# Router logits taken from channels through the output projection, and the routing of a token tile done one step sooner

**Trace summary.** The page is one execution under the profiler, slowest core; times in us unless marked ns, Lnnn a source line. Parts: engine busy times, 40 slices in busy tenths (PEclk is TensorE's granted clock), DMA queues, the critical chain, the costliest instruction groups (busy, mean ns, idle before and its releaser), DMA issues.

```text
span 219.0 us, 3891 instructions
## 1 busy us (share of the span) xinstructions
PE 186.1 (85%) x1207; PEld 161.9 (74%) x1207; DVE 169.1 (77%) x504; ACT 116.7 (53%) x292; POOL 114.6 (52%) x127
## 2 busy tenths in 40 slices
PE   7979978998999999995874796999999999999200
PEld 4657865987877778884753685999999999999200
DVE  7699988999999999999953503776865866876744
ACT  3675746969698796948075103815616427325100
POOL 8144370627859393966844740064654735757700
PEclk9999999999999999999985599999999999999955
DMA  3899950000000000000010113342633615239657
GB/s 101 263 364 350 406 217 1 0 3 26 22 28 12 23 18 26 27 24 24 12 39 27 61 40 122 108 133 70 203 81 125 196 33 192 79 103 336 171 202 260
DMA packets 17475, 24.81 MB, mean 113 GB/s; under 512 B 2472, under 2 KB 9648, under 8 KB 17456
## 3 DMA queue, kind: packets, MB, share of 16 engines
q1 hardware_dynamic: 14320, 19.30, 27.3%
q0 software_dynamic: 2304, 4.24, 5.6%
q10 hardware_dynamic: 832, 1.05, 1.3%
HBM read 12.44 MB, written 12.66 MB: 115 GB/s over the span
## 4 chain that ended last, share of the span: by engine, by line
PE 46%; issue 16%; DVE 16%; POOL 7%; ACT 6%; DMA 6%; POOLq 1%; DVEq 0%; SPq 0%; ACTq 0%
PE bank L1337 15%; PE wide L1308 11%; PE wide L1180 5%; DVE state L794 4%; DVE wide L781 3%; POOL slots L357 3%; PE bank L1295 2%; POOL qs L336 2%; DMA own_in<-own 2%; PE bank L1153 2%; DMA own<-y,tags 2%; PE wide L1195 1%; PE bank L1139 1%; DMA xe<-slots 1%; PE wide L1320 1%
## 5 line engine op out<-in xcount | busy, mean ns | idle before, releaser
L397 POOL DMA_INDIRECT pairs<-y,tags x30 | 29.1, 971 | 34.5 <-DVE y L1030 29.4
L357 POOL DMA_INDIRECT slots<-rows,slot x32 | 31.6, 987 | 29.6 <-DVE slot L896 18.3
L336 POOL TENSOR_TENSOR qs<-state,qT 128x512 f32<-128x512 f32 x24 | 30.8, 1283 | 16.8 <-DVE state L794 16.5
L794 DVE TENSOR_TENSOR_SCAN state<-decay,wide 128x512 f32<-128x512 f32 x32 | 38.8, 1211 | 0.3
L1337 PE MATMUL bank<-w,h 128*128 128x128 f32 x320 | 37.3, 275 | 0.2 <-DVE h L1005 0.2
L1337 PEld LDWEIGHTS bank<-w,h 128*128 128x128 f32 x320 | 36.7, 192 | 0.4 <-DVE h L1005 0.4
L1180 PE MATMUL wide<-qs,pick 128*128 128x256 f32 x128 | 32.2, 384 | 1.9 <-POOL qs L336 1.9
L1180 PEld LDWEIGHTS wide<-qs,pick 128*128 128x128 f32 x128 | 23.1, 190 | 9.4 <-POOL qs L336 4.0
L622 ACT CAST x_hi<-bank 128x384 fp32r<-128x384 f32 (+1 forms) x16 | 6.7, 426 | 36.0 <-PE bank L1295 36.0
L998 DVE TENSOR_TENSOR h<-h_relu 128x640 f32<-128x640 f32 x28 | 23.0, 822 | 3.3 <-ACT h_relu L635 2.9
L781 DVE TENSOR_TENSOR wide<-wide,kT 128x512 f32<-128x512 f32 x32 | 21.9, 685 | 0.8
(11 more groups left out here) (158 smaller groups left out, 418.0 us busy)
## 6 DMA issues: line engine op xcount, KB each, us to landing
slots<-empty_rows SPq DMA_DIRECT2D x8, 325.0 KB, 7.0
xe<-slots SPq DMA_DIRECT2D x8, 325.0 KB, 3.1
w<-L_ffn_c_fc SPq DMA_DIRECT2D x8, 256.0 KB, 3.4
w<-L_ffn_c_proj SPq DMA_DIRECT2D x8, 256.0 KB, 3.6
pair_in<-pairs SPq DMA_DIRECT2D x4, 512.0 KB, 5.4
pairs<-zero_rows SPq DMA_DIRECT2D x6, 320.0 KB, 6.2
own<-zero_rows SPq DMA_DIRECT2D x6, 320.0 KB, 5.7
own_in<-own SPq DMA_DIRECT2D x6, 256.0 KB, 4.1
```

The lines of the kernel that those rows point to most:

```text
L336: nc.gpsimd.tensor_tensor(qs[:, j % 2, :].rearrange("p (e t) -> p e t", e=2), state[:, j % 2, :].rearrange("p (e t) -> p e t", e=2), qT[:, ...
L357: nc.gpsimd.indirect_dma_start(out=slots, out_offset=bass.IndirectOffsetOnAxis(ap=slot[:, q, t, c:c + 1].bitcast(u32), axis=0), in_=rows[: ...
L397: nc.gpsimd.indirect_dma_start(out=table, out_offset=bass.IndirectOffsetOnAxis(ap=tags[:, b, j, 1:2].bitcast(u32), axis=0), in_=y[:, b, j, ...
L794: nc.vector.tensor_tensor_scan(state[:, j % 2, :], decay[:, b, :], VE[j % 2], 0.0, ALU.mult, ALU.add).then_inc(S["scan_done"], 1)
```

**Timings so far.**

| what | value |
|---|---|
| time, median of 3 (lowest to highest) | 221.47 us (220.43 to 223.94) |
| the profiled execution, its own time | 220.9 us |
| span of that execution in the trace | 219.0 us |
| VectorE (DVE) busy | 169.1 us, 77% |
| TensorE (PE) busy | 186.1 us, 85% |
| ScalarE (ACT) busy | 116.7 us, 53% |
| GpSimd (POOL) busy | 114.6 us, 52% |
| chain that ended last: PE, issue, DVE | 46%, 16%, 16% |
| the same, POOL, ACT, DMA | 7%, 6%, 6% |
| scatters of token rows (L357) | 32, 987 ns each |

**Task.**

```
def _layernorm(x, axis=-1, eps=1e-05):
    m = jnp.mean(x, axis=axis, keepdims=True)
    v = jnp.var(x, axis=axis, keepdims=True)
    return (x - m) / jnp.sqrt(v + eps)

# attention, 16 heads of 8 channels, on xn = layernorm(x)
q, k, v, g = rmsnorm(xn @ Wq), rmsnorm(xn @ Wk), rmsnorm(xn @ Wv), xn @ Wg
gt = log_sigmoid(xn @ Wgt) / 16
o = rmsnorm(gated_recurrence(q, k, v, gt))       # S_t = exp(gt)*S_(t-1) + k_t^T v_t ; o_t = q_t S_t
x = x + (silu(g) * o) @ Wo                       # called x1 in the kernel

# experts, on xf = layernorm(x1)
logits = xf @ w_g.T                              # (2048, 8)
top_logits, top_idx = top_k(logits, 2)
router_probs = softmax(top_logits)
rank = place of the (choice, token) pair within its expert ; valid = rank < 640
buf[top_idx, rank] = xf
h = square(relu(buf @ c_fc)) ; expert_out = h @ c_proj
out = x1 + sum(expert_out[top_idx, rank] * router_probs * valid)
```

**Change tried.**

- `xall` and `x1` get 8 more columns per token tile, for logits. For each sequence TensorE multiplies the normed input with the centred router (`x_logits`), ScalarE scales the result by the token's deviation and writes it beside the input (`scale_logits`). `Wo` times the centred router stands beside `Wo` (`wo_x`). One matmul with the identity (`residual`, 272 columns) and two of 136 columns (`project_o`) then give `x1` and its logits together.
- The transpose of the normed rows, its copy and the logits after it are gone. The best two are taken from the logits of `x1` unscaled; the exponential of their gap takes the scale of the second layernorm.
- Best, index and one-hot of a sequence come one step sooner, right after its `x1`; count, place and slot number follow in the next step, ahead of the last `key_value`. GpSimd does its two reads of the state in a row and then four scatters in a row.
- Last sequence: the product of output and silu is made while the norm is still being worked out (`silu_o`, `gate_last`), the residual matmul goes ahead of the last `reduce`, the norm's sum goes to another bank, VectorE makes the first of the two normed rows, and two pairs of warming matmuls are put into the drain.
- Two VectorE operations with two constants become operations with a tensor (`one`, `drop`).
- Once, ahead of the loop and in step 0: the centred router (`mean_router`), a transpose of `Wo`, its product with the router, and four small copies.
- `log_norms`, the sum of the logarithms, stays on VectorE.

```
+            def deviations(a, z):
+                act.wait_ge(S["ln1_rs"], 6 if z <= GROUPS[2][1] else 10)
+                nc.scalar.activation(ln1_std[:, a:z], ln1_log[:, a:z], ACT.Exp, scale=0.5).then_inc(S["std_ready"], 1)
+
+            def scale_logits(q):
+                act.wait_ge(S["xlg_ps"], q + 1)
+                act.wait_ge(S["std_ready"], 1 if q * TT < GROUPS[2][1] else 2)
+                for t in range(TT):
+                    nc.scalar.activation(logits_of(xall, q, t), XLG[:, t * EXPERTS:(t + 1) * EXPERTS], ACT.Copy,
+                                         scale=ln1_std[:, q * TT + t:q * TT + t + 1]).then_inc(S["xlg_ready"], 1)
...
             def exp_gap(q):
-                act.wait_ge(S["top"], q * 2 + 1)
+                act.wait_ge(S["gap_ready"], q + 1)
+                act.wait_ge(S["ln2"], q * 2 + 2)
                 for t in range(TT):
-                    nc.scalar.activation(e_gap[:, t:t + 1], top[:, t, 0:1], ACT.Exp, bias=top[:, t, 1:2],
-                                         scale=-1.0).then_inc(S["egap"], 1)
+                    nc.scalar.activation(e_gap[:, t:t + 1], gap[:, t:t + 1], ACT.Exp,
+                                         scale=ln2_rstd[:, t:t + 1]).then_inc(S["egap"], 1)
...
+                if s == SEQS - 1:
+                    exp_gap(s - 1)
+                    normed_rows(s - 1, o, 1)
...
                 if s == SEQS - 1:
                     square_o(s, b)
-                if within(s - 1, SEQS):
+                if within(s - 1, SEQS - 1):
                     normed_rows(s - 1, o, 0)
+                if s == SEQS:
+                    exp_gap(s - 1)
...
-                if within(s - 1, SEQS):
-                    copy_xn2(s - 1)
```

GpSimd's order in a step:

```
                 if within(s, SEQS):
                     read_out(s, b, 1)
-                if within(s - 3, SEQS):
-                    dispatch(s - 3, o, 0, 0)
-                if within(s, SEQS):
                     read_out(s, b, 2)
-                if within(s - 3, SEQS):
-                    dispatch(s - 3, o, 1, 0)
                 if within(s - 2, SEQS):
                     dispatch(s - 2, b, 0, 1)
                     dispatch(s - 2, b, 1, 1)
+                    dispatch(s - 2, b, 0, 0)
+                    dispatch(s - 2, b, 1, 0)
```

VectorE's order in a step, and after the last step:

```
+            def silu_o(q, b):
+                dve.wait_ge(S["osq_ready"], q + 1)
+                dve.wait_ge(S["silu_ready"], q + 1)
+                dve.wait_ge(S["y_ready"], q)
+                nc.vector.tensor_tensor(r_silu[:, :], OT[b][:, 0:T], silu[:, b, :], ALU.mult).then_inc(S["osilu_ready"], 1)
+
+            def gate_last(q):
+                dve.wait_ge(S["osilu_ready"], 1)
                 dve.wait_ge(S["r_o"], q * 2 + 2)
+                dve.wait_ge(S["x1_ps"], q)
+                nc.vector.tensor_tensor(yT[:, :], r_silu[:, :], r_o[:, :], ALU.mult).then_inc(S["y_ready"], 1)
...
-                if within(s - 2, SEQS):
-                    best(s - 2)
                 if within(s, SEQS):
                     scan(s, b, 1)
+                    key_value(s, b, 2)
                 if within(s - 2, SEQS):
-                    best_index(s - 2)
-                if within(s, SEQS):
-                    key_value(s, b, 2)
+                    sum_of_two(s - 2)
                 if within(s - 1, SEQS):
                     gate_o(s - 1, o)
+                if within(s - 2, SEQS):
+                    chance(s - 2)
+                    own_place(s - 2)
                 if s == 1:
                     first_stats(4)
                 if within(s, SEQS):
                     scan(s, b, 2)
                 if within(s - 2, SEQS):
-                    one_hot(s - 2)
+                    places(s - 2)
                 if within(s, SEQS):
                     key_value(s, b, 3)
+                    scan(s, b, 3)
                 if within(s, SEQS):
-                    scan(s, b, 3)
                     read_out_last(s, b)
                 if within(s - 1, SEQS):
                     second_stats(s - 1)
-                if within(s - 2, SEQS):
-                    sum_of_two(s - 2)
-                    own_place(s - 2)
+                    best(s - 1)
+                    second_mean(s - 1)
                 if within(s - 1, SEQS):
-                    second_mean(s - 1)
-                if within(s - 2, SEQS):
-                    add_hot(s - 2)
-                    chance(s - 2)
+                    best_index(s - 1)
+                    gap_of_two(s - 1)
...
                 if within(s - 1, SEQS):
+                    one_hot(s - 1)
                     second_shift(s - 1)
-                if within(s - 2, SEQS):
-                    places(s - 2)
+                    add_hot(s - 1)
...
             q = SEQS - 1
-            norm_gate(q, q % 2)
-            gate_o(q, q % 2)
-            best(q - 1)
-            best_index(q - 1)
-            one_hot(q - 1)
+            sum_of_two(q - 1)
+            silu_o(q, q % 2)
+            own_place(q - 1)
+            chance(q - 1)
+            places(q - 1)
+            gate_last(q)
             second_stats(q)
             second_mean(q)
-            sum_of_two(q - 1)
-            own_place(q - 1)
-            add_hot(q - 1)
-            chance(q - 1)
-            second_shift(q)
-            places(q - 1)
             best(q)
             best_index(q)
+            gap_of_two(q)
             one_hot(q)
+            second_shift(q)
+            normed_rows(q)
+            add_hot(q)
             sum_of_two(q)
-            add_hot(q)
+            own_place(q)
             chance(q)
-            own_place(q)
             places(q)
```

TensorE:

```
+            def residual(q):
+                if q == SEQS - 1:
+                    pe.wait_ge(S["x1_ready"], q)
+                if q == 0:
+                    pe.wait_ge(S["w_o"], 16)
+                    pe.wait_ge(S["wlg_ready"], 2)
+                pe.wait_ge(S["xlg_ready"], (q + 1) * TT)
+                nc.tensor.matmul(wide_bank(q)[:, 0:WX], ident[:, :], xall[:, q, :], start=True, stop=False)
+
+            def project_o(q):
                 pe.wait_ge(S["y_ready"], q + 1)
+                if q < SEQS - 1:
+                    residual(q)
                 for t in range(TT):
-                    nc.tensor.matmul(OT[b][:, t * C:(t + 1) * C], ident[:, :], xall[:, q * TT + t, :], start=True, stop=False)
-                    last = nc.tensor.matmul(OT[b][:, t * C:(t + 1) * C], yT[:, t:T:TT], wo_s[:, :], start=False, stop=True)
+                    at = t * (C + EXPERTS)
+                    last = nc.tensor.matmul(wide_bank(q)[:, at:at + C + EXPERTS], yT[:, t:T:TT],
+                                            wo_x[:, t * EXPERTS:t * EXPERTS + C + EXPERTS], start=False, stop=(t == TT - 1))
                 last.then_inc(S["x1_ps"], 1)
...
                     reduce(s, b, 2)
+                    if s == SEQS - 1:
+                        residual(s)
+                        keep_warm(WARM_DRAIN, FA)
                     reduce(s, b, 3)
...
                 if s == SEQS - 1:
+                    count(s - 1)
+                if within(s, SEQS):
                     mean_o(s, b)
-                if within(s - 1, SEQS):
-                    transpose_xn2(s - 1, o)
-                if within(s, SEQS - 1):
-                    mean_o(s, b)
-                if within(s - 1, SEQS):
-                    logits(s - 1)
+                if s == SEQS - 1:
+                    keep_warm(WARM_DRAIN, FA)
```

More of the change, by code:

```diff
@@ L21 @@
 OUT_ROWS = N + CAP
-WARM_START, WARM = 4, 18
+WX = TT * C + 2 * EXPERTS
+WARM_START, WARM_DRAIN, WARM = 4, 2, 18
 CLEAR = TOP_K * N // P * C
@@ L69, in preln_gla_moe @@
         eps_o = sb("eps_o", [P, 1])
-        wq_s, wk_s, wv_s, wg_s, wo_s = (sb(n, [P, C]) for n in ("wq_s", "wk_s", "wv_s", "wg_s", "wo_s"))
+        wq_s, wk_s, wv_s, wg_s = (sb(n, [P, C]) for n in ("wq_s", "wk_s", "wv_s", "wg_s"))
         wgt_s = sb("wgt_s", [P, HEADS])
@@ L83, in preln_gla_moe @@
         ln1_shift = sb("ln1_shift", [P, SEQS * TT])
+        ln1_std = sb("ln1_std", [P, SEQS * TT])
         xn = sb("xn", [P, TT, C])
@@ L128, in preln_gla_moe @@
         off = sb("off", [P, TT, TOP_K])
+        drop = sb("drop", [P, TT, TOP_K])
+        one = sb("one", [P, TT])
         slot_f = sb("slot_f", [P, TT, TOP_K])
@@ L159, in preln_gla_moe, with tile_of, x_of, x1_of @@
         HP = [wide[:, 0:2, 0:HALF], wide[:, 2:4, 0:HALF]]
+        XLG, WLG = TA[:, T:T + TT * EXPERTS], TA[:, C:C + EXPERTS]
+        def tile_of(n):
+            return slice(EXPERTS + n % TT * C, EXPERTS + (n % TT + 1) * C)
+        def x_of(n):
+            return xall[:, n // TT, tile_of(n)]
+        def x1_of(n):
+            return x1[:, n // TT, tile_of(n)]
+        def logits_of(both, q, t):
+            at = 0 if t == 0 else WX - EXPERTS
+            return both[:, q, at:at + EXPERTS]
+        def x1_part(g):
+            return x1[:, g * PART // TT:(g + 1) * PART // TT, EXPERTS:EXPERTS + TT * C]
+        def sum_part(table):
```

(128 more changed lines are left out.)

78 lines of the change are left out of this document (42 added, 36 removed).

**Estimate beforehand.** VectorE was taken to bound the middle of the attention part, so the gain had to come from the drain: 4.6 us sooner, less 0.5 us at the start and some tenths in the loop, about 4 us: 217.5 us, range 215.0 to 220.5.

**Outcome.** Run time went up by 3.3%.

The changed kernel took 227.98 us (median of 4 runs, 227.35 to 229.36) against 221.09 us for the kernel before (median of 4, 220.43 to 223.94): 1.033 times as long, 95% interval 1.026 to 1.040. It is slower, and the forecast was 217.5 us.

The account below looks back on a forecast made before the run.

Parts of the forecast that it names:

- The change takes nothing from VectorE there and adds one small subtraction a step, so the loop stays the same or loses some tenths.: Middle of the attention part, VectorE busy 11.79 us of 12: loop time unchanged or some tenths of a microsecond longer.
- ScalarE's extra copies in step 0 cost about 0.5 us.: Start of the loop, step 0: added ScalarE copies were to cost about 0.5 us in all.
- The drain becomes 4.6 us shorter, with the last scatter near 123.4 us.: Drain, experts waiting for the last scatter: it starts near 123.4 us instead of 128.03, landing and load unchanged.
- the expected lateness of about 1 us: Drain, sequence 7: its square, at 110.10 us before, was to come about 1 us later, behind new ScalarE work.
- `x1` was expected half a microsecond sooner: Drain, sequence 7: product made ahead and residual taken off give back some 1.5 us; `x1` near 115.2 instead of 115.71.
- From `x1` to the slot numbers, put at 3.7 us instead of 7.7: Drain, sequence 7: without shift, rows, transpose, copy and logits this takes 3.7 us, so slots at about 119 us.
- The strongest way to the other side: a low TensorE clock at the start of the experts, and half a microsecond of ScalarE work a step, about 226 us.: Experts' start at clock 0.57 loses some 5 us, ScalarE half a microsecond each step; slower by over 2%: chance 0.05.

**Why the prediction was wrong.**

**The main cause of the measured outcome.** In the loop over the sequences, where VectorE sets the pace, the change put two tiny VectorE operations (`e_sum`, 128x2, behind the third `key_value`, and `off`, 128x4, behind the third scan) under GpSimd's products of the state, 1.28 us each. In 5 of the 8 sequences `e_sum` begins inside such a product, in 6 of 8 `off` does, and each then lasts until the product has ended. In the mean of 8 executions `e_sum` went from 0.149 to 0.793 us and `off` from 0.162 to 0.962, together 11.5 us of the 12.0 us that VectorE's busy time grew by. With only `e_sum` and the block of slot arithmetic that holds `off` moved to places where GpSimd multiplies nothing, and all the rest of the change kept, the kernel took 215.2 us against 227.98 (the kernel before, timed beside it, took 219.31), and VectorE's busy time was back at 169.1 us. With the operands of before put back and the places of the change kept it took 228.53 us; with the new operands in the kernel before it took 219.74. So it is the place that costs, and not the operands.

The Trainium skill bears on this: SBUF — State Buffer, Who interferes with whom, says that a VectorE instruction with two SBUF inputs contends with a GpSimd instruction that reads SBUF, that `tensor_scalar` can contend in a mode that uses both ports, and that the one that comes second "fully blocks". This case's traces agree: in both forms the operation ends 0.01 to 0.03 us after GpSimd's product. That the cause is a shared port rather than something else that the two engines share is the Trainium skill's statement; the runs show the blocking, and that it goes with the place.

**"The change takes nothing from VectorE there and adds one small subtraction a step, so the loop stays the same or loses some tenths."** This is the step that failed. It counted VectorE's operations and took it that each would cost what it had cost before, 0.15 to 0.16 us for these two. The operations were indeed nearly the same ones; their neighbours on GpSimd were not. From VectorE's first product of the state to its last, seven steps, it took 12.7 us more (99.47 for 86.79). The trace of before had what was needed: `e_sum` at 72.08 us and `off` at 73.79 us stand in a gap of GpSimd's products from 70.53 to 77.32 us, and the diff takes both out of that gap.

**"ScalarE's extra copies in step 0 cost about 0.5 us."** No such cost is seen: the first VectorE product of the state came at 20.66 us in the changed kernel, at 21.40 in the kernel before, and at 20.66 in the kernel before with only the new operands, so the 0.74 us between the first two is no gain of the change either. With the two waits gone the seven steps took 87.07 us, 0.28 more than before, and that holds everything else that the change adds to the loop.

**"The drain becomes 4.6 us shorter, with the last scatter near 123.4 us."** The mechanism was right. From VectorE's last product of the state to the experts' first matmul it took 24.99 us before and 21.54 after, 3.45 less. With the two operations moved it took 20.45, which is 4.54 less, and the last scatter stood at 123.37 us instead of 128.03. The size is less sure than it looks, because the drain of before is not the same in every execution: in the kernel before with only the new operands it took 24.00 us, at a granted clock of 0.79 (112 to 128 us) where the profiled execution of before had 0.57. Measured from there the moved kernel's drain is 3.55 us shorter. With the two operations moved the chain of waits (start us, us, what) ends the drain with these rows:

```profile
123.37 2.29 DMA slots<-rows,slot
...
125.74 2.64 DMA xe<-slots
```

In the changed kernel itself the same chain stood 13 us later. These are rows of its drain, of the timeline and then of the chain of waits:

```profile
123.31 0.36 ACT L561 ACTIVATE o_sq<-wide 128x256 f32<-128x256 f32 x1
...
125.17 1.91 PE L1177 MATMUL bank<-spare,mean_all 128*128 128x256 f32 x4
...
126.90 1.06 PE L1287 MATMUL wide<-wo_x,yT 128*128 128x136 f32 x4
...
128.00 0.39 ACT L577 COPY x<-wide 128x272 f32<-128x272 f32 x1 [1.67 <-PE wide L1287]
...
131.59 0.16 DVE L981 TENSOR_TENSOR slot<-slot_f,off 128x4 int32<-128x4 f32 x1
...
132.53 0.97 POOL L395 DMA_INDIRECT slots<-rows,slot  x1 [1.89 <-DVE slot L981]
```

```profile
136.37 2.29 DMA slots<-rows,slot
...
138.73 2.90 DMA xe<-slots
```

The square of the last sequence came 3.2 us after VectorE's last product (120.13 to 123.31), against 1.9 us before (108.19 to 110.10): the expected lateness of about 1 us was 1.3. `x1` was expected half a microsecond sooner. Counted from VectorE's last product it came after 7.52 us before and 7.87 in the changed kernel; with the two operations moved after 7.04, but in the kernel before with only the new operands after 6.63. That `x1` comes sooner is thus not shown; the gain of the drain lies behind it. From `x1` to the slot numbers, put at 3.7 us instead of 7.7, it took 3.75 (128.00 to 131.75).

The drain with the two operations moved is 1.1 us shorter than the changed kernel's, and the two traces show where. From the first matmul of the norm's sum to its logarithm it took 1.17 us against 1.68, from the projection to the copy of `x1` 0.78 against 1.10, and the load of `xe` 2.64 against 2.90. In these two stretches of TensorE the granted clock was 1.00 in both with the operations moved (111.5 to 112.8 and 114.2 to 115.1 us), and 0.65 and 0.67 in the changed kernel (123.7 to 125.4 and 126.9 to 128.0 us). Why the clock fell in the one and not in the other was not tried. The warming matmuls put into the drain, between the two stretches, took 1.91 us in the changed kernel, from 125.17, and 1.03 in the other. In both kernels the projection began 0.06 us after `yT` had ended, at 126.90 and at 114.24, so they did not hold its start.

**"The strongest way to the other side: a low TensorE clock at the start of the experts, and half a microsecond of ScalarE work a step, about 226 us."** The time came out near that figure by another way. The clock was 1.00 from 140 to 152 us, where the experts begin, their part took 85.0 us against 85.8, and ScalarE was busy 117.0 us in all against 116.7.

**What to carry to other kernels.**

When operations are moved on VectorE, look up what GpSimd runs at the new place, not only the length of what is moved: 2 elements a partition cost 1.1 us here under a GpSimd product. A bottleneck engine that is 98 to 99% busy before and after can still be waiting; compare the mean duration of each group of lines between the two traces, and the period of a step. If a group's mean has grown for the same shape, look at its start and end beside the other engine's instructions, and try the move alone before giving up a change whose other parts pay.

**What the runs showed of the hardware that was not expected.**

- The wait for GpSimd stands in the profile as VectorE's busy time: `e_sum` as 1.13 us of work, with 0.0 us of idle time in front of `off`. Nothing in the columns of idle time or their releasers points to GpSimd.
- A one-input tensor_scalar on 128x2 waits exactly as the two-input form does (1.13 us from 85.42 to 86.55 under a product that ends at 86.52). Not every small operation under such a product waits. In the kernel with the two operations moved, one product ran from 78.24 to 79.52 us, and under it a reciprocal of 128x2 and a product with one input in PSUM took what they always take:

```profile
78.24 1.28 POOL L369 TENSOR_TENSOR qs<-state,qT 128x512 f32<-128x512 f32 x1
...
78.81 0.15 DVE L958 RECIPROCAL rows<-e_sum 128x2 f32<-128x2 f32 x1
78.88 0.18 DVE L964 TENSOR_TENSOR hot_pos<-bank,hot 128x48 f32<-128x48 f32 x1
```

- GpSimd's scatters did not hold VectorE: in the changed kernel a scatter ran from 78.43 to 79.46 us, and `hot`, two operations with both inputs in SBUF, ran inside it from 79.13 and took 0.27 us together; `base`, again with both inputs in SBUF, began inside it at 79.32 and took 0.16.
- The other way round something may be held: in four steps of the changed kernel's loop the second scatter took 1.33 to 1.34 us (one from 76.78) instead of about 1.0, and VectorE's own product of the state (76.59 to 77.28, both inputs in SBUF) was under way as it began. With the two operations moved the product had ended (70.92) before the first scatter began (71.06), and that scatter took 1.01 us and the next 0.97. No run was made for this alone.
